# Softmax reciprocals by DMA through a row in HBM in place of spreading products on TensorE

## The diff under test

The spreading products and their constants go. What brings the reciprocals to all partitions is now DMA, three transfers per half: the 128x16 reciprocals to a row in HBM, and from there, repeated, to 64 partitions for the first heads and to 64 for the second. They land in `o_t` itself. `o_un` becomes [128, 2, 2, 4, 256]: a further transfer copies the second heads' products to partitions 64 to 127, so that one VectorE instruction multiplies two pairs over all 128 partitions, in place in `o_t`. Four such multiplications (`mul0` to `mul3`) replace sixteen. The reciprocals aren't split any more. `q_him` becomes a slice of one tensor. The hand-written order is a new one throughout: among other things `yT0` stands ahead of `mT3`, `recip1` ahead of `s9`, and the first `kt` in slot 3. In the tail, the multiplications stand in slot 6, where `bc` stood in 5 and 6.

```diff
 SLOTS = [
-    "S0 s4 s5 m s6 m s7 xT0 xT0 m m S1 m qt4 qt4 m mT1 qt4 qt4",
-    "S0 m s8 S1 m qkv02 qt5 qt5 qt5 qt5 qkv12 m m m m",
-    "S0 s9 m recip1 s10 qt6 qt6 qt6 qt6 m S1 s11 m m m m qkv00 mT2",
-    "qkv10 S0 m s12 m m S1 bc4 bc5 qt7 qt7 qt7 qt7 m bc6 m m s13",
-    "S0 bc7 S1 m s14 m s15 kt0 m kt0 stats kt0 rstd kt0 kt1 norm m m kt1 kt1 kt1 m mT3 yT0",
-    "S0 qkv01 m m S1 m qt0 yT1 recip0 qt0 m qt0 m qt0 m",
-    "qt1 S0 qt1 qt1 qt1 s0 qt2 qt2 S1 qt2 s1 qt2 m s2 m s3 m zT0 zT0 m m m qkv11 mT0",
-    "S0 S1 bc0 m bc1 bc2 m m qt3 qt3 qt3 qt3 m m bc3 m",
+    "s4 S0 s5 s6 m S1 m s7 mul0 xT0 xT0 mul1 m m m m",
+    "S0 qt4 qt4 qt4 mT1 m qt4 qkv02 qkv12 m qt5 S1 qt5 qt5 qt5 m m m s8 m",
+    "S0 recip1 S1 m s9 qt6 qt6 qt6 qt6 m m s10 s11 m qkv00 qkv10 m mT2 m",
+    "S0 s12 s13 S1 kt0 kt0 m qt7 mul2 qt7 qt7 qt7 m m mul3 m kt0 m kt0 m",
+    "S0 m s14 m kt1 m s15 kt1 S1 kt1 m kt1 m m yT0 mT3",
+    "stats S0 yT1 m qt0 qt0 m m qkv01 qt0 qt0 S1 m qt1 m qt1 zT0 zT0 qt1 qt1 recip0 m",
+    "S0 rstd m s0 S1 s1 s2 m s3 m m qkv11 qt2 qt2 qt2 qt2 m mT0 m",
+    "qt3 S0 S1 m m m m m qt3 qt3 norm qt3 m",
 ]
...
+TAIL_PRODUCTS_AT = 6
+TAIL_AT = {("yT", 0): 7, ("yT", 1): 8, ("zT", 0): 9}
...
-            def spread_reciprocals(st, half, batch):
-
-                sp.wait_ge(recip_lo_ready, st.count(2, half + 1, batch))
-                for first, part in ((0, recip_hi), (32, recip_lo)):
-                    sp.dma_start(recip_parts[half][first:first + PAIRS, :].bitcast(F32).rearrange("h (b t) -> h b t", t=16),
-                                 part[:, :].bitcast(F32)).then_inc(recip_in[half], 16)
+            def second_heads(st, half, batch):
+
+
+                sp.wait_ge(sums_in[half], st.count(16, 16, batch))
+                sp.dma_start(o_un[DH:P, half, 0, :, :].rearrange("p s i -> p (s i)"),
+                             o_un[0:DH, half, 1, :, :].rearrange("p s i -> p (s i)")).then_inc(second_in[half], 16)
+
+            def reciprocals_to_row(st, half, batch):
+
+                sp.wait_ge(recip_ready, st.count(2, half + 1, batch))
+                sp.dma_start(recip_rows[half].rearrange("h (b t) -> (h b) t", t=16),
+                             recip[:, :]).then_inc(rows_in[half], 16)
+
+            def reciprocals_to_all(st, half, batch):
+
+
+                sp.wait_ge(rows_in[half], st.count(16, 16, batch))
+                if half == 0 and not st.prep:
+                    sp.wait_ge(z_ready, B - 1)
+                for h in range(2):
+                    sp.dma_start(o_t[h * DH:h * DH + DH, 4 * half:4 * half + 4, :].rearrange("p s i -> p (s i)"),
+                                 recip_rows[half, h:h + 1].broadcast_to([DH, 4 * N])).then_inc(recip_in[half], 16)
...
                 if st.attn:
                     high_parts(st, 2, 0)
                 if st.out:
-                    spread_reciprocals(st, 1, -1)
+                    second_heads(st, 1, -1)
+                    reciprocals_to_row(st, 1, -1)
+                    reciprocals_to_all(st, 1, -1)
                 if st.attn:
                     maxima(st, 2, 0)
                     high_parts(st, 3, 0)
                     maxima(st, 3, 0)
                     gather_sums(st, 0, 0)
-                    spread_reciprocals(st, 0, 0)
+                    second_heads(st, 0, 0)
+                    reciprocals_to_row(st, 0, 0)
                 if st.prep:
                     high_parts(st, 0, 1)
+                if st.attn:
+                    reciprocals_to_all(st, 0, 0)
+                if st.prep:
                     maxima(st, 0, 1)
                     high_parts(st, 1, 1)
...
-                if kind == "bc":
-
-                    for h in range(2):
-                        ins = dve.tensor_tensor(o_t[h * DH:h * DH + DH, u[1], :], o_un[0:DH, u[1], h, :],
-                                                ps[h * DH:h * DH + DH, 0:N], ALU.mult)
-                    ins.then_inc(o_t_ready, 1)
...
-                dve.wait_ge(recip_ready, st.count(2, half + 1, batch))
-                dve.tensor_copy(recip_hi[:, :], recip[:, :]).then_inc(recip_hi_ready, 1)
-                dve.wait_ge(recip_hi_ready, st.count(2, half + 1, batch))
-                dve.tensor_tensor(recip_lo[:, :], recip[:, :], recip_hi[:, :].bitcast(F32),
-                                  ALU.subtract).then_inc(recip_lo_ready, 1)
+
+            def normalise_heads(st, quarter, batch):
+
+                half, two = quarter // 2, slice(2 * quarter, 2 * quarter + 2)
+                own = slice(quarter % 2 * 2, quarter % 2 * 2 + 2)
+                if quarter % 2 == 0:
+                    dve.wait_ge(second_in[half], st.count(16, 16, batch))
+                    dve.wait_ge(recip_in[half], st.count(32, 32, batch))
+                dve.tensor_tensor(o_t[:, two, :], o_un[:, half, 0, own, :], o_t[:, two, :], ALU.mult).then_inc(o_t_ready, 1)
...
-                if kind == "bc":
-
-                    half = u[1] // 4
-                    if u[1] % 4 == 0:
-                        pe.wait_ge(recip_in[half], st.count(32, 32, ahead(u)))
-                    ins = pe.matmul(ps[:, 0:N], select[:, 2 * (u[1] % 4):2 * (u[1] % 4) + 2, :].rearrange("k h d -> k (h d)"),
-                                    recip_parts[half][:, :], start=True, stop=True)
```

More of the change, by code:

```diff
@@ L210, in slot_parts @@
         parts = [("part", u, part, part == PARTS[u[0]] - 1) for _, u in units(st, s) for part in range(PARTS[u[0]])]
-        return [("recip", 1)] * (s == TAIL_RECIPROCALS_AT) + parts
+        return ([("recip", 1)] * (s == TAIL_RECIPROCALS_AT)
+                + [("mul", 2), ("mul", 3)] * (s == TAIL_PRODUCTS_AT) + parts)
     held = {"scores": st.attn, "pv": st.attn if s >= 1 else st.out, "un": st.attn if s >= 2 else st.out,
-            "stats": st.norm, "rstd": st.norm, "norm": st.norm}
+            "stats": st.norm, "rstd": st.norm, "norm": st.norm, "recip": (st.attn, st.out), "mul": (st.out,) * 4}
     return [w for w in ORDER[s]
-            if (not st.tail and has(st, w[1]) if w[0] == "part" else not st.tail and (st.attn, st.out)[w[1]] if w[0] == "recip"
+            if (not st.tail and has(st, w[1]) if w[0] == "part" else held[w[0]][w[1]] and not (st.tail and s > 1 - w[1] // 2) if w[0] in ("recip", "mul")
                 else held[w[0]])]
@@ L321, in adaln_layer @@
         q_hilo = [sb(f"q_hilo{i}", [P, HEADS, N], F32R) for i in range(2)]
-        q_him = [sb(f"q_him{i}", [DH + 1, 4, N], F32R) for i in range(2)]
+        q_him_all = sb("q_him_all", [P, 8, N], F32R)
+        q_him = [q_him_all[:, 4 * i:4 * i + 4, :] for i in range(2)]
+        recip_rows = nc.dram_tensor("recip_rows", (2, 2, 4 * N), F32, kind="Internal").ap()
         neg_max_t = [sb(f"neg_max_t{i}", [4 * C, P], F32R) for i in range(2)]
@@ L326, in adaln_layer @@
         probs_lo = [sb(f"probs_lo{i}", [P, C, 2, N], F32R) for i in range(2)]
-        o_un = sb("o_un", [DH + 1, PAIRS, 2, N])
+        o_un = sb("o_un", [P, 2, 2, 4, N])
         sums = sb("sums", [P, 16])
         recip = sb("recip", [P, 16])
[L331 to L334, removed]
         o_t = sb("o_t", [P, PAIRS, N])
@@ L387, in adaln_layer @@
         pool_lo_ready = sem("pool_lo_ready")
-        o_un_ready, recip_ready, recip_hi_ready, recip_lo_ready, o_t_ready = (
-            sem("o_un_ready"), sem("recip_ready"), sem("recip_hi_ready"), sem("recip_lo_ready"), sem("o_t_ready"))
+        o_un_ready, recip_ready, o_t_ready = sem("o_un_ready"), sem("recip_ready"), sem("o_t_ready")
         sums_in = [sem(f"sums_in{i}") for i in range(2)]
+        second_in = [sem(f"second_in{i}") for i in range(2)]
+        rows_in = [sem(f"rows_in{i}") for i in range(2)]
         recip_in = [sem(f"recip_in{i}") for i in range(2)]
@@ L667, in step @@
                             act.wait_ge(pv_done, st.count(8, s - 1))
-                            act.activation(o_un[:, (s - 2) % 8, :, :].rearrange("p h i -> p (h i)"), o_ps[s % 2][0:DH + 1, :],
+                            pair = (s - 2) % 8
+                            if st.number != 0 and pair < 4:
+                                act.wait_ge(o_t_ready, st.count(4, pair // 2 + 1, -1))
+                            act.activation(o_un[0:DH + 1, pair // 4, :, pair % 4, :],
+                                           o_ps[s % 2][0:DH + 1, :].rearrange("p (h i) -> p h i", h=2),
                                            ACT.Copy).then_inc(o_un_ready, 1)
@@ L911, in unit @@
                 before = last_in_bank(st, place)
-                if st.tail and u == ("bc", PAIRS // 2):
+                if st.tail and u == ("yT", 0):
                     pe.wait_ge(probs_ready, 2 * B * PAIRS)
-                if st.tail and u == ("bc", PAIRS // 2 + 1):
+                if st.tail and u == ("zT", 0):
                     pe.wait_ge(o_un_ready, B * PAIRS)
```

33 lines of the change are left out of this document (12 added, 21 removed).

## What the kernel has to compute

```
mod = silu(c) @ wmod                        # six rows of 128 per batch: sa, ca, ga, sb, cb, gb
h   = layernorm(x) * (1 + ca) + sa
q   = rope(h @ Wq)      16 heads of 64;   k, v = h @ Wkv      4 heads of 64 (k with rope)
out = softmax(q k^T / 8) v                  # each k, v head serves 4 q heads
x   = x + ga * (out @ Wo + bo)
h   = layernorm(x) * (1 + cb) + sb
x   = x + gb * (gelu(h @ bw1^T + b1) @ bw2^T + b2)   # bw = mean|w| * sign(w), 512 hidden features
```

## Baseline

| | |
|---|---|
| median of 3 runs | 700.91 us (699.69 to 700.97) |
| profiled execution | 700.25 us, span 698.5 us |
| TensorE busy | 668.9 us, 96% of the span, 3733 matmuls |
| VectorE / ScalarE / GpSimd busy | 516.5 / 551.4 / 430.1 us |
| DMA | 24.75 MB, mean 35 GB/s |
| TensorE's granted clock | 0.99 of full speed |
| chain that ended last | TensorE 90%, VectorE 3%, ScalarE 3% |

### Profiler output for the unedited kernel

One profiled execution on the slowest core, in us unless ns is written; L12 is line 12 of the kernel. 1 busy time (PEld: TensorE's weight loads), 2 busy tenths in 40 slices (PEclk: granted clock), 3 DMA queues, 4 the chain that ended last, 5 costly groups with the idle time before them and its releaser, 6 DMA issues.

```text
span 698.5 us, 13530 instructions
## 1 busy us (share of the span) xinstructions
PE 668.9 (96%) x3733; PEld 519.5 (74%) x3733; DVE 516.5 (74%) x1196; ACT 551.4 (79%) x1149; POOL 430.1 (62%) x397
## 2 busy tenths in 40 slices
PE   4698999999999999999999999999999999998897
PEld 3566787877777787878787777778787878667786
DVE  6566777778788777777787778887777877778762
ACT  4478887888787888878887878787887888768676
POOL 1657685857686776768585768577676758543110
PEclk9699999999999999999999999999999999999999
DMA  8111111011111111111102111111111110200111
GB/s 241 31 32 33 33 26 39 18 38 28 32 31 32 32 20 29 32 32 32 31 16 43 20 32 31 32 32 28 26 27 33 32 34 18 48 17 3 39 39 46
DMA packets 31580, 24.75 MB, mean 35 GB/s; under 512 B 16688, under 2 KB 26944, under 8 KB 31552
## 3 DMA queue, kind: packets, MB, share of 16 engines
q1 hardware_dynamic: 31552, 24.40, 16.6%
HBM read 4.47 MB, written 2.10 MB: 9 GB/s over the span
## 4 chain that ended last, share of the span: by engine, by line
PE 90%; DVE 3%; ACT 3%; POOL 1%; issue 1%; DMA 0%; SPq 0%; POOLq 0%; DVEq 0%
PE o_ps L1021 15%; PE o_ps L1011 11%; PE unit_ps L957 9%; PE score_ps L992 8%; PE unit_ps L946 8%; PE score_ps L994 8%; PE unit_ps L973 8%; PE o_ps L1078 4%; PE unit_ps L931 3%; PE unit_ps L932 3%; PE unit_ps L933 3%; PE unit_ps L967 2%; PE unit_ps L961 2%; PE unit_ps L1055 1%; PE unit_ps L1056 1%
## 5 line engine op out<-in xcount | busy, mean ns | idle before, releaser
L521 POOL TENSOR_TENSOR probs_lo<-probs,probs_hi 128x512 fp32r<-128x512 f32 x160 | 202.1, 1283 | 67.7 <-ACT probs_hi L662 67.6
L772 DVE TENSOR_REDUCE w_all<-unit_ps 128x2 f32<-128x512 f32 x256 | 166.2, 685 | 52.4 <-PE unit_ps L957 50.9
L659 ACT ACTIVATE probs<-score_ps 128x512 f32<-128x512 f32 x256 | 150.6, 589 | 21.2 <-PE score_ps L994 18.6
L507 POOL TENSOR_TENSOR rot_sum<-rot_a,rot_b 128x512 f32<-128x512 f32 (+1 forms) x96 | 104.7, 1097 | 99.3 <-DVE rot_b L764 99.0
L511 POOL TENSOR_TENSOR qk_rot<-rot_sum,qk_rot 128x512 fp32r<-128x512 f32 (+1 forms) x96 | 105.0, 1101 | 36.3 <-ACT qk_rot L609 36.3
L957 PEld LDWEIGHTS unit_ps<-k_hi,q_hilo 128*128 128x128 f32 x512 | 88.7, 191 | 41.3 <-issue 17.9
L957 PE MATMUL unit_ps<-k_hi,q_hilo 128*128 128x256 f32 x512 | 118.3, 318 | 0.7 <-ACT q_hilo L591 0.4
L946 PEld LDWEIGHTS unit_ps<-ident_r,qk_rot 128*128 128x128 f32 x640 | 101.9, 194 | 17.7 <-issue 4.3
L946 PE MATMUL unit_ps<-ident_r,qk_rot 128*128 128x128 f32 x640 | 110.2, 264 | 4.6 <-POOL qk_rot L511 3.8
L992 PE MATMUL score_ps<-q_hilo,k_hi 128*128 128x512 f32 x256 | 112.9, 441 | 1.1 <-DMA q_him<-neg_max_t 1.1
L777 DVE TENSOR_TENSOR o_t<-o_un,unit_ps 64x256 f32<-64x256 f32 x248 | 103.5, 417 | 4.4
(11 more groups left out here) (120 smaller groups left out, 1123.4 us busy)
## 6 DMA issues: line engine op xcount, KB each, us to landing
q_him<-q_hilo SPq DMA_DIRECT2D x64, 256.0 KB
out_x<-w_all SPq DMA_DIRECT2D x16, 128.0 KB, 1.8
xa<-in_L_attn_x SPq DMA_DIRECT2D x3, 640.0 KB, 7.5
q_him<-neg_max_t SPq DMA_DIRECT2D x64, 4.0 KB
w_all<-in_L_attn_Wq SPq DMA_DIRECT2D x1, 512.0 KB, 5.3
w_sb<-in_L_ffn_w SPq DMA_DIRECT2D x2, 256.0 KB, 3.0
wo_sb<-in_L_attn_Wo SPq DMA_DIRECT2D x1, 512.0 KB, 8.2
sums<-o_un SPq DMA_DIRECT2D x32, 8.0 KB, 2.0
```

What stands on the lines that cost most here:

```text
L507: pool.tensor_tensor(total, rot_a[k % 2][:, 0:heads, :], rot_b[k % 2][:, 0:heads, :], ALU.add).then_inc(rot_summed, 1)
L521: pool.tensor_tensor(probs_lo[s % 2][:, jc, :, :], probs[s % 2][:, jc, :, :], probs_hi[s % 2][:, jc, :, :].bitcast(F32), ALU.subtract).the ...
L659: ins = act.activation(probs[s % 2][:, jc, :, :].rearrange("p h i -> p (h i)"), score_ps[jc][:, :], ACT.Exp, scale=SCALE)
L772: dve.tensor_reduce(neg_max[u[1] // 4][:, first:first + C], ps[:, :].rearrange("p (c j) -> p c j", c=C), AX.X, ALU.max, negate=True).then_ ...
```

## Measured

The edit saved 2.3% of the run time.

The changed kernel takes 683.73 us, median of 4 runs (683.46 to 686.47), beside 700.42 us for the kernel before. The ratio is 0.9771 with a 95% interval of 0.9744 to 0.9799: 2.3% faster. That is 7 us above the predicted 676.6. It lies in the range of 670 to 688 us that made room for the rivals, but outside the forecast's own range of 671 to 680. The profiled execution has a span of 681.7 us, 16.8 us less than before, where the sum had 24.3.

A forecast was written before the change was run, and what follows sets the result against it. TensorE's instruction order was taken as the bound. Products 15.1, late readers 7.6, step 15 1.0 and tail 2.1, less 1.5 for waits, gave 24.3 us: 676.6 us, own range 671 to 680, eight in ten 670 to 688.

The forecast's parts named there:

- the first two terms: TensorE: removed spreading products, 0.94 us a batch (15.1 in all), and gaps waiting for late VectorE readers, 0.54 (7.6).
- The way of the reciprocals: SP's queue: row lands after 2.0 us, repetitions and maxima in time; cost 0, bounds 0 to 1 us a batch.
- rival (c): Repetitions come late, scores of slots 4 and 0 wait for maxima; at 2.2 us each 712 us; chance 0.05.
- rival (d): Repetitions and the maxima behind them come partly late, 0.5 us a batch, 684 us; chance 0.10.
- The margin for the maxima: Before slot 4's first score product: maxima land 0.3 to 1.2 us before it needs them.
- Step 15: Step of batch 15: TensorE's idle 0.97 us before L961 (`mT3`) goes, 1.0 us.
- rival b: VectorE and GpSimd locks reach TensorE through slots 4 and 0's fifth product, 0.5 us a batch, 682 us; chance 0.10.
- Rival (a): Only the products' time comes back, the new order's stalls replacing the old ones; about 685 us; chance 0.16.
- The ends: Tail MLP steps that held `bc4` to `bc7` save 2.6 us, 0.5 of it already among the products; start 0.

The follow-up runs named there:

- the row first: Changed kernel with the row to HBM issued ahead of the copy of the second heads in both halves: 674.49 us, 0.9637 to the kernel before.
- the maxima first: Changed kernel with the maxima of quarters 2 and 0 issued ahead of the repetitions in SP's program: 707.61 us, 1.0103 to the kernel before.

## Looking back

### Why the prediction was right, and where it was off

**The direction and the first two terms.** TensorE's order is the clock, and taking time out of it shortened the kernel. The forecast put 0.94 us a batch on the products and 0.54 on late readers, 1.48 together. The changed kernel shows 0.99. With the row first, where no transfer holds TensorE, it is 37.73 - 36.04 = 1.69. So the two terms were there, together 0.2 us a batch larger than the sum had them, and a new wait took 0.70 back. The runs don't part the one term from the other. They do show that neither edit brings them alone: the new transfer in the old order is worth 2 us (5 us with the row first), and the new order with the old products, placed as in that list, costs 39.

**The step that failed.** It is "The way of the reciprocals", where the landing of the row was taken from the sums at 2.0 us, and the end of it, "I take 0 for both". The sums have no large copy just ahead of them; the row has two copies of 256 KB, issued 1.27 and 0.64 us before it. It lands after 3.18 us. SP waits for it, so the repetitions and then the maxima are late. The prediction had named both copies as issues in SP's queue, and "A row in HBM that lands after 3.2 us and not 2.0" as the same as slow repetitions, but priced it nowhere in the sum. Its own signs point here: `yT0` to `yT0` was to be 36.2 to 36.3 us and is 36.74, and the score products of slot 4 were not to wait for DMA and do so in 15 steps, for the maxima behind the repetitions. Moving the copy behind the row alone gave 9.2 us back. This is the place of rival (c) and the size of rival (d), which had 0.5 us a batch and 684 us, at a chance of 0.10. The time lies in the wide range only because that range made room for such rivals.

**What it cost.** In a batch 0.70 us: about 0.4 at slot 4's first score product (7.0 us of "issue" in 15 times, 1.35 of them in step 15), and about 0.2 at `yT0`, which is the part that went when the multiplication was left out; the last 0.1 isn't placed. The margin for the maxima, 0.3 to 1.2 us in the forecast, came out below nothing by that 0.4. The bound of 0 to 1 us a batch holds it.

**Step 15.** The forecast had 1.0 us there for `mT3` beside the products' 0.94. Of these 1.94, 0.07 came. The timeline of TensorE in step 15 of the changed kernel shows two waits:

```profile
597.19 0.30 PE L980 MATMUL unit_ps<-ident,w_all 128*128 128x128 f32 x1 [0.77 <-DVE w_all L793]
...
602.60 0.47 PE L1004 MATMUL score_ps<-q_hilo,k_hi 128*128 128x512 f32 x1 [1.35 <-issue]
```

The second is slot 4's first score product, waiting for the maxima. It is gone with the row first, and with it 1.48 us. In this step no work for a next batch lies between the score products: without its wait, TensorE would reach that product 6.6 us after the row's issue at 594.64, and in the batch shown above 7.3 us after it (310.04 - 302.52, less 0.23). The prediction took the margins of the full batches for this step. The first wait is a term that the forecast didn't have. It is `mT2`, which waits 0.77 us for VectorE's last maximum ahead of it, and it is as long with the row first (in the kernel before only `mT3` waits in this step):

```profile
588.62 0.30 PE L980 MATMUL unit_ps<-ident,w_all 128*128 128x128 f32 x1 [0.77 <-DVE w_all L793]
```

So the new order took the stall from `mT3` here and put most of it at `mT2`, and of the 1.94 us 1.55 came with the row first.

**The lock (rival b).** Its mechanism is there. L814 takes 680 to 1790 ns, 1081 in the mean, against 681 to 694 with GpSimd half as busy, within the 0.67 to 1.9 us that were named. Its price on TensorE isn't 0.5 us a batch. It is about 0.2 in the changed kernel and none that shows once the data are in time, so the 1.5 us in the sum for it were too much by the steady part. Rival (a), new stalls in the new order, isn't seen in the full batches, where the period of 36.04 leaves no room for it; `mT2` in step 15 is the one place where it came true.

**The ends.** The rest after the last `yT0` gave 3.06 us, against 2.6 (2.1 and the 0.5 among the products). The start gave 0.84, against 0; with the row first it gave 0.18 by the same count, so it isn't a saving of the memsets, and what it is stays open.

**The sum again.** With the row first the span is 671.8 us, 26.7 below the one before: 0.18 at the start, 21.94 in 13 periods, 1.55 in step 15 and 3.03 at the end. The forecast without its 1.5 us of waits was 25.8. In the measured 16.8 two misses work against each other: the late row, with what the multiplications add behind it, takes 9.9 us away, and without it the change brings 26.7 where the sum had 24.3.

The kernel with the row ahead of the second heads is the fastest of those that do the whole computation: 674.49 us.

### What to carry to other kernels

A small transfer that someone waits for is priced by what stands ahead of it in its queue, and not by an equal one that goes alone; put it first and send the large copies while it travels. Where a product on the bounding engine is replaced by a chain of transfers, count each link from its real place in the queue, together with what is queued behind the last wait (here the maxima). Where an edit and a new order come together, try each alone: here neither had more than a fifth of the gain.

### What the hardware showed that was not expected

The source of a repetition decides its speed. The same 256 KB over 64 partitions land after 3.8 us from a row in HBM, and after 16.4 us from one partition of SBUF, with the DMA engines at 35 GB/s in all while busy 0.57 of the time. And of the idle time before L1004 in the changed kernel's trace, 7.0 us are named "issue" and 0.9 a DMA, although with the row first, where nothing but transfers moved, all but 0.6 us of both is gone, and with the maxima first all but 0.4: a wait for a transfer can stand under "issue" in the groups.
